# A graph network on one core: in the two passes of 32 columns the adjacency tiles become the stationary operand

## The chip, the cores and the metric

One core of one Trainium2 chip runs the whole kernel. The metric is the device time of one execution in microseconds. The kernel before took 3929.93 us (median of 3 runs, 3925.36 to 3936.12).

## The reference, cut to what matters

6250 nodes of 64 features and 206250 edges go through four layers, with a layer norm after each. The change lies in layer 1, two graph convolutions of 32 hidden features:

```
def gcn_conv(x, W, b, src, dst, n):
    h = x @ W                                   # 64 -> 32, then 32 -> 64
    deg = segment_sum(ones, dst) + 1.0
    dis = rsqrt(deg); norm = dis[src] * dis[dst]
    agg = segment_sum(h[src] * norm[:, None], dst)
    agg = agg + h * (dis * dis)[:, None]
    return agg + b
h = relu(gcn_conv(x, W1, b1)); return gcn_conv(h, W2, b2)
```

Layer 0 is a message layer with edge features, layer 2 an attention layer with a softmax over the edges of a node, layer 3 two convolutions of 64 features with batch norms. Output: the 6250 x 64 features.

## The kernel before, in words

Nodes stand in NB = 49 blocks of 128 (P). While the edges are first worked through (layer 0), the kernel also makes an adjacency matrix of fp8 counts: for each destination block a row of TILES = 50 tiles of 128 x 128 (the 50th tile holds edges that found no place in the others and is multiplied by the destination block's own rows), 6400 bytes a partition, stored in HBM as `adj`. In a tile the partition is the source node and the column the destination node.

A convolution is a pass over this matrix. There are four, n0 = 0 and 1 with tables of 32 columns (layer 1), n0 = 2 and 3 with 64 (layer 3). A pass goes through RANGES = 7 ranges of GROUP = 7 destination blocks, and q counts ranges over all passes. AR has 14 slots, two ranges of 7 tile rows. `sync_pass` (L1399) loads a range from SyncE's queue in seven transfers, and from q = 2 on waits until `a_used` says that range q - 2 has been collected. The first two ranges of pass 0 are loaded long before the pass begins.

`dve_pass` (L1456) makes the table on VectorE: `scale_of` (a peak over the partitions, one TensorE matmul for all of them), then T2 in fp16, for a table of 32 columns in three parts that add up to the fp32 value, with a column of ones that counts edges (96), zeros after it. Then it takes each range as it is weighed and runs `finish`: `finish0` (L1567) scales, adds the bias and applies relu; `finish1` (L1585) adds to X and does a layer norm, in which ScalarE takes one square root (`root`).

`pe_pass` (L1408): for each source block t, T2 is the stationary operand (128 x 128, fp16) and the adjacency tiles of the seven destination blocks move, 4 and 3 of them in two matmuls of 512 and 384 columns (L1421); the 50th tile is done per block (L1424). The sums come out by feature (partition) and node (column) in two PSUM banks. ScalarE copies them to OT (`act_pass`, L1450). TensorE then weighs (L1434): per destination block a fp32 matmul with OT stationary and a right side that adds the three parts (SUM32, 33 columns, pass 0) or adds them and multiplies by the weights (W12, the 32 x 64 matrix three times below each other, pass 1). The result is by node. Range k - 1 is weighed after range k is collected.

Every operation that goes through `do` makes VectorE wait for its end before the next. The order of the work is written out by hand for each engine; the semaphores `a_rows`, `a_used`, `turned_kept`, `weighed`, `weighed_taken` join them. The weights are loaded at the start from SyncE's queue (L2085 and around); TensorE waits for all W_LOADS of them, the biases behind them, before the message layer's linear product.

Of the kernel before, what the change touches and what calls it, by code (L numbers as in the profile page):

```python
# [9 lines left out]
ALU = mybir.AluOpType  # L10
ACT = mybir.ActivationFunctionType
AX = mybir.AxisListType.X

P = 128
# [1019 lines left out]
def gnn_kernel(nc, a, out):  # L1034
# [13 lines left out]
    with ctx:  # L1048
# [43 lines left out]
        SUM32 = sb("SUM32", [P, 33])  # L1092
        W12 = sb("W12", [P, D])
# [159 lines left out]
        W_LOADS = 13 + 3 + 10  # L1253
# [13 lines left out]
        PASS_W = (SUM32, W12, W31, W32)  # L1267
# [175 lines left out]

        def act_pass(act, n0, w):
            for k in range(RANGES):
                q = n0 * RANGES + k
                act.wait_ge(S("a_used"), q + 1)
                if q >= 2:
                    act.wait_ge(S("weighed"), q - 1)
                act.copy(OT[q % 2][:, :], ps[:, q % 2 * 2:q % 2 * 2 + 2, :].rearrange("p b n -> p (b n)")[:, 0:GROUP * P]).then_inc(S("turned_kept"), 1)  # L1450
                if w and k > 0:
                    root(act, w)
            if w:
                root(act, w)
# [51 lines left out]
        def pe_after_edges(pe):  # L1506
# [3 lines left out]
            pe_pass(pe, 0)  # L1510
            pe_total(pe, ps[:, 6, 0:2], oks[:, 6:8])
            pe_peak(pe)
            pe_pass(pe, 1)
# [13 lines left out]
        def act_after_edges(act):  # L1527
# [6 lines left out]
            act_pass(act, 0, 0)  # L1534
            act_pass(act, 1, GROUP)
# [12 lines left out]
        def dve_after_edges(dve):  # L1548
# [18 lines left out]
            def finish0(v, b0, nb):  # L1567
                h = LT32[:, b0:b0 + nb, :]
                do(CP(chk[:, b0:b0 + nb], v[:, :, 32]))
                TT(h, v[:, :, 0:32], over(disb[:, b0:b0 + nb], 32), ALU.mult).then_inc(S("weighed_taken"), 1)  # L1570
                dve.wait_ge(S("weighed_taken"), b0 // GROUP + 1)
                do(TT(h, h, row(bias[:, 2, 0:32], nb), ALU.add))
                do(STT(T32[:, b0:b0 + nb, :], h, 0.0, over(dis[:, b0:b0 + nb], 32), ALU.max, ALU.mult))
            dve_pass(dve, 0, T32, finish0)


# [15 lines left out]
            dve_pass(dve, 1, T32, finish1)  # L1592
# [409 lines left out]
        def _(sp):  # L2002
# [82 lines left out]
            for h in range(3):  # L2085
                load(W12[32 * h:32 * h + 32, :], a["L1_gnn_W2"], "loaded_w")
                n += 1
# [262 lines left out]
        def _(dve):  # L2350
# [6 lines left out]
            for t in (srcG, W11, WN, SUM32, W12):  # L2357
                do(dve.memset(t[:, :], 0.0))
# [132 lines left out]
            for h in range(3):  # L2491
                do(CP(SUM32[32 * h:32 * h + 32, 0:32], ident[32 * h:32 * h + 32, 32 * h:32 * h + 32]))
            do(dve.memset(SUM32[96:97, 32:33], 1.0))

# [41 lines left out]
```

## Time and profile before

| | |
|---|---|
| profiled execution | 3931.86 us, span 3930.0 us, mean granted clock 0.842 |
| busy share of the span | PE 72%, DVE 70%, ACT 47%, POOL 47% |
| pass 0, first to last collecting matmul | 2264.39 to 2407.31 us of the span |
| pass 1 | 2426.04 to 2568.48 us |
| passes 2 and 3 | from 3519.31 and from 3715.04 us |

The edge stage lasts to about 2180 us, then come the linear products and a layer norm, passes 0 and 1, the attention (about 2611 to 3480), and passes 2 and 3. Times in the rows are microseconds from the start of the span. PE is TensorE's matmuls, PEld its weight loads, DVE VectorE, ACT ScalarE, POOL GpSimd, SPq the queue of SyncE, which issues transfers. A matmul's record includes its way through the array, about 0.2 us, so records of a dense stream overlap. The granted clock 1.00 is 2.4 GHz and 0.50 is 1.2 GHz. Idle time of an engine that doesn't set the end costs nothing.

### The profile page before, as it was taken

What the parts mean: (1) busy time and instruction counts of PE and PEld (TensorE: products, weight loads), DVE (VectorE), ACT (ScalarE), POOL (GpSimd) and SP (SyncE); (2) the same over time, 40 slices, a digit from 0 to 9 for tenths busy, and PEclk for the clock granted to TensorE, in tenths of its full rate; (3) what the DMA queues carried; (4) which work ended last, traced back from release to release, by engine and by line L of the source; (5) the groups of instructions that cost most, each with busy time, mean ns of one, the idle gap of its engine ahead of it and who ended that gap; (6) DMA issues with size and microseconds to landing.
All of it is one profiled execution on the core that took longest, in us unless ns stands there. A gap on an engine that the chain in (4) does not pass through costs nothing.

```text
span 3930.0 us, 96535 instructions
## 1 busy us (share of the span) xinstructions
PE 2838.2 (72%) x39611; PEld 2306.0 (59%) x39611; DVE 2751.6 (70%) x4994; ACT 1836.3 (47%) x3573; POOL 1846.6 (47%) x2034
## 2 busy tenths in 40 slices
PE   3666666666666766666666598968999899839593
PEld 3555555555555555555554454558888888825251
DVE  4788887888887888887886601358888888870505
ACT  1466676766766767766666200024444444400000
POOL 4677777777777777777775000013333333300000
PEclk6799999999998999998997699977777777769796
DMA  7466656666656566666644355624444443427270
GB/s 178 161 219 237 231 197 231 219 235 230 223 195 243 208 237 232 218 205 245 210 164 147 152 221 221 261 91 162 148 151 162 162 151 148 153 117 291 119 290 20
DMA packets 224976, 754.83 MB, mean 192 GB/s; under 512 B 68653, under 2 KB 82797, under 8 KB 218264
## 3 DMA queue, kind: packets, MB, share of 16 engines
q1 hardware_dynamic: 171736, 690.67, 48.0%
q0 software_dynamic: 52800, 57.90, 5.0%
q8 instruction: 325, 5.32, 0.6%
q14 instruction: 115, 0.94, 0.1%
HBM read 433.12 MB, written 315.25 MB: 190 GB/s over the span
## 4 chain that ended last, share of the span: by engine, by line
PE 37%; DVE 21%; POOL 13%; DMA 10%; issue 9%; ACT 7%; SPq 2%; DVEq 0%; POOLq 0%; ACTq 0%
PE ps L1421 13%; POOL cells L2143 13%; DMA RB<-cells 5%; PE ps L1756 4%; DMA cells<-empty 3%; PE ps L1706 3%; PE ps L1747 2%; ACT TA L2311 2%; DVE r_hot L2428 2%; DVE hot L2429 2%; ACT MB L1799 2%; PE ps L2202 2%; DVE MB L1921 2%; PE ps L2206 2%; PE ps L2181 2%
## 5 line engine op out<-in xcount | busy, mean ns | idle before, releaser
L2143 POOL DMA_INDIRECT cells<-rows,idx x1628 | 1574.5, 967 | 552.9 <-issue 487.9
L2311 ACT ACTIVATE TA<-ps 128x512 fp8e4<-128x512 f32 x1225 | 676.1, 601 | 513.2 <-PE ps L2206 502.1
L2206 PE MATMUL ps<-hot,r_hot 128*128 128x256 fp8e4 x2450 | 421.3, 289 | 476.9 <-DVE hot L2429 456.0
L2206 PEld LDWEIGHTS ps<-hot,r_hot 128*128 128x128 fp8e4 x2450 | 201.4, 101 | 609.9 <-DVE hot L2429 534.3
L1421 PE MATMUL ps<-AR,T 128*128 128x512 fp8e4 (+1 forms) x2744 | 532.2, 356 | 34.8 <-DVEq L1279 34.8
L1838 POOL TENSOR_TENSOR step<-ext 50x129 f32<-50x129 f32 x49 | 54.2, 1105 | 1025.1 <-ACT ext L1807 1025.1
L2428 DVE TENSOR_TENSOR r_hot<-ps,RB 128x512 fp8e4<-128x512 f32 (+1 forms) x637 | 422.2, 663 | 151.8 <-DMA RB<-cells 147.8
L1421 PEld LDWEIGHTS ps<-AR,T 128*128 128x128 f16 x2744 | 270.6, 99 | 287.5 <-DVEq L1279 35.8
L2429 DVE TENSOR_TENSOR hot<-ps,RB 128x512 fp8e4<-128x512 f32 (+1 forms) x637 | 419.3, 658 | 0.0
L2308 ACT CAST TD<-ps 128x512 fp8e4<-128x512 f32 (+1 forms) x637 | 363.2, 570 | 56.6 <-PE ps L2202 20.0
L2202 PE MATMUL ps<-hot 128*128 128x128 fp8e4 x2450 | 252.3, 226 | 181.4 <-ACT TA L2311 176.3
L2440 DVE SCALAR_TENSOR_TENSOR Y<-ps,Y 128x512 f16<-128x512 f32 (+1 forms) x343 | 216.6, 632 | 196.9 <-ACT Y L2326 194.6
L1450 ACT COPY OT<-ps 128x896 f32<-128x896 f32 x28 | 25.3, 905 | 599.1 <-PE ps L1424 599.1
L1788 ACT COPY HK<-ps 128x476 f32<-128x476 f32 (+1 forms) x392 | 182.3, 521 | 261.9 <-PE ps L1706 255.5
L2181 PE MATMUL ps<-WE,xT 128*128 128x136 f32 (+1 forms) x1628 | 283.6, 313 | 12.3 <-ACT rows L2289 8.7
L2202 PEld LDWEIGHTS ps<-hot 128*128 128x128 fp8e4 x2450 | 153.9, 99 | 229.4 <-issue 215.9
L2224 PE MATMUL ps<-G,TA 128*128 128x64 f16 x4900 | 259.5, 197 | 9.7 <-DVE Y L2440 8.9
L2235 PE MATMUL ps<-Y,hot 128*128 128x129 f16 x2450 | 263.0, 231 | 1.2 <-DVE Y L2440 1.2
L2224 PEld LDWEIGHTS ps<-G,TA 128*128 128x128 fp8e4 x4900 | 238.5, 101 | 38.4 <-issue 14.9
L2181 PEld LDWEIGHTS ps<-WE,xT 128*128 128x128 f32 (+1 forms) x1628 | 236.8, 211 | 17.7 <-issue 12.0
L1756 PEld LDWEIGHTS ps<-MB,dh 128*128 128x128 fp8e4 x2450 | 224.6, 127 | 22.0 <-DVE MB L1921 18.6
L1756 PE MATMUL ps<-MB,dh 128*128 128x136 f16 x2450 | 229.2, 277 | 10.7 <-DVE MB L1921 6.1
(268 smaller groups left out, 4993.5 us busy)
## 6 DMA issues: line engine op xcount, KB each, us to landing
AR<-adj SPq DMA_DIRECT2D x196, 800.0 KB, 9.9
cells<-empty SPq DMA_DIRECT2D x49, 1750.0 KB
RB<-cells SPq DMA_DIRECT2D x49, 1750.0 KB, 7.8
xe<-edge_attr SPq DMA_DIRECT2D x73, 704.0 KB
d_hots<-hot SPq DMA_DIRECT2D x49, 800.0 KB
r_turned<-TA SPq DMA_DIRECT2D x49, 800.0 KB
adj<-TA SPq DMA_DIRECT2D x49, 800.0 KB
d_turned<-TD SPq DMA_DIRECT2D x49, 800.0 KB
```

The source lines that it names most:

```text
L1421: pe.matmul(ps[:, b0 + h, 0:(m1 - m0) * P].rearrange("p (m n) -> p m n", n=P), T2[:, t, :], AR[:, s0 + m0:s0 + m1, t * P:(t + 1) * P], sta ...
L1756: last = pe.matmul(ps[:, 6, 0:2 * KW_], dh[n % 3][:, t * P:(t + 1) * P], MB[n % 2][:, t, :, :].rearrange("p a f -> p (a f)"), start=t == 0 ...
L2143: g.indirect_dma_start(out=cells, out_offset=bass.IndirectOffsetOnAxis(ap=idx[c % 4][0:m, u:u + 1], axis=0), in_=rows[c % 4][0:m, u, :], i ...
L2181: last = pe.matmul(ps[0:n, 1, v * 136:(v + 1) * 136], xT[:, k, 0:n], WE[:, :], start=True, stop=True)
L2202: last = pe.matmul(ps_fill[f % 2][:, k * P:(k + 1) * P], d_hot[i % 2][:, t0 + k, :], ident8, start=True, stop=True)
L2206: last = pe.matmul(ps_fill[f % 2][:, at:at + 2 * P].rearrange("p (k n) -> p k n", k=2), r_hot[g % 3][:, k, :], ident_and(i % 2, t), start= ...
L2224: last = pe.matmul(ps_gat[m % 2][:, t - 2 * UNIT * (u // 2), :], TA[:, i % 2, 0, t * P:(t + 1) * P], G[:, q, half, :], start=half == 0, st ...
L2235: last = pe.matmul(ps_z, d_hot[i % 2][:, t, :], Y[m % 3][:, t - 2 * UNIT * (u // 2), :], start=t == 0, stop=t == TILES - 1, skip_group_che ...
L2308: act.copy(TD[:, i % 2, t0 * P:(t0 + n) * P], ps_fill[f % 2][:, 0:n * P], saturate=False).then_inc(S("fill_kept"), 1)
L2311: act.activation(TA[:, i % 2, :, t1 * P:(t1 + m) * P].rearrange("p k (t n) -> p t k n", n=P), ps_fill[f % 2][:, 0:2 * P * m].rearrange("p ...
L2428: TT(r_hot[g % 3][:, 0:n, :], at, RB[i % 2][:, t0:t0 + n, D + HEADS].unsqueeze(2).to_broadcast([P, n, P]), ALU.is_equal, saturate=False)
L2429: TT(d_hot[i % 2][:, t0:t0 + n, :], at, RB[i % 2][:, t0:t0 + n, D + HEADS + 1].unsqueeze(2).to_broadcast([P, n, P]), ALU.is_equal, saturat ...
```

## The change

T2 holds two parts (64 columns) and not three, and in pass 0 a 65th column of ones. In `pe_node_pass` an adjacency tile is the stationary operand and 65 (64) columns of T2 move; 50 such matmuls per destination block add up in PSUM, 350 for a range, all in one bank. The sums come out by node. VectorE adds the two parts with one reduction. In pass 0 `finish0` follows directly, without ScalarE or weighing. In pass 1 TensorE turns the seven blocks of a range with two transposes (4 and 3 blocks of 32 columns side by side), ScalarE copies the two, and TensorE multiplies them by W12, which now holds the weights four times along its diagonal (128 x 256): one matmul of 256 and one of 192 columns. Transposes of range k - 1 are issued after three blocks of range k, its weighing after five. Passes 2 and 3 stay. SUM32 is gone, W12 takes four small loads and not three.

```diff
--- before.py
+++ after.py
@@ -1089,8 +1089,7 @@
         WU = sb("WU", [P, D])
         W11 = sb("W11", [P, D])
         WN = sb("WN", [P, 2 * (D + 2 * HEADS)])
-        SUM32 = sb("SUM32", [P, 33])
-        W12 = sb("W12", [P, D])
+        W12 = sb("W12", [P, 4 * D])
         W31 = sb("W31", [P, D])
         W32 = sb("W32", [P, D])
         bias = sb("bias", [P, 11, D])
@@ -1250,7 +1249,7 @@
             return u.shape[1]
 
 
-        W_LOADS = 13 + 3 + 10
+        W_LOADS = 14 + 3 + 10
         cursor[0] = PHASE
         T2 = sb("T2", [P, NB, P], F16)
         cursor[0] += P * 0 + NB * D * 4
@@ -1264,7 +1263,7 @@
         RANGES = NB // GROUP
         T32 = T[:, :, :].rearrange("p b f -> p (b f)")[:, 0:NB * 32].rearrange("p (b f) -> p b f", b=NB)
         LT32 = LT[:, :, :].rearrange("p b f -> p (b f)")[:, 0:NB * 32].rearrange("p (b f) -> p b f", b=NB)
-        PASS_W = (SUM32, W12, W31, W32)
+        PASS_W = (None, None, W31, W32)
 
         done = [0]
         roots, peaks, sums_n = [0], [0], [0]
@@ -1440,6 +1439,97 @@
                 if k > 0:
                     weigh(k - 1)
             weigh(RANGES - 1)
+
+
+        def pe_node_pass(pe, n0):
+            w = 2 * 32 + (1 if n0 == 0 else 0)
+
+            def collect(k, ms):
+                q = n0 * RANGES + k
+                s0 = q % 2 * GROUP
+                if ms[0] == 0:
+                    pe.wait_ge(S(f"a_rows{q % 2}"), 16 * GROUP * (q // 2 + 1))
+                    if q >= 2:
+                        pe.wait_ge(S("sums_taken"), q - 1)
+                for m in ms:
+                    for t in range(TILES):
+                        last = pe.matmul(ps[:, q % 2, m * w:(m + 1) * w], AR[:, s0 + m, t * P:(t + 1) * P], T2[:, t if t < NB else k * GROUP + m, 0:w],
+                                         start=t == 0, stop=t == TILES - 1)
+                if ms[-1] == GROUP - 1:
+                    last.then_inc(S("a_used"), 1)
+
+            def turn_sums(k):
+                pe.wait_ge(S("sums_taken"), RANGES + k + 1)
+                if k >= 2:
+                    pe.wait_ge(S("turned_kept"), RANGES + k - 1)
+                pe.transpose(ps[:, 2 + k % 2, 0:P], T32[:, k * GROUP:k * GROUP + 4, :].rearrange("p b f -> p (b f)"), ident[:, :])
+                pe.transpose(ps[0:96, 2 + k % 2, P:2 * P], T32[:, k * GROUP + 4:(k + 1) * GROUP, :].rearrange("p b f -> p (b f)"), ident[:, :]).then_inc(S("sums_turned"), 1)
+
+            def weigh(k):
+                q = RANGES + k
+                pe.wait_ge(S("turned_kept"), q + 1)
+                if k >= 2:
+                    pe.wait_ge(S("weighed_taken"), q - 1)
+                pe.matmul(ps[:, 4 + q % 2, 0:4 * D], OT[q % 2][:, 0:P], W12[:, :], start=True, stop=True)
+                pe.matmul(ps[:, 4 + q % 2, 4 * D:GROUP * D], OT[q % 2][0:96, P:2 * P], W12[0:96, 0:3 * D], start=True, stop=True).then_inc(S("weighed"), 1)
+
+            pe.wait_ge(S("table_ready"), n0 + 2)
+            if n0 == 0:
+                pe.sem_inc(S("weighed"), RANGES)
+                for k in range(RANGES):
+                    collect(k, range(GROUP))
+                return
+            for k in range(RANGES):
+                collect(k, range(0, 3))
+                if k > 0:
+                    turn_sums(k - 1)
+                collect(k, range(3, 5))
+                if k > 0:
+                    weigh(k - 1)
+                collect(k, range(5, GROUP))
+            turn_sums(RANGES - 1)
+            weigh(RANGES - 1)
+
+        def act_node_pass(act):
+            act.sem_inc(S("turned_kept"), RANGES)
+            for k in range(RANGES):
+                q = RANGES + k
+                act.wait_ge(S("sums_turned"), k + 1)
+                if k >= 2:
+                    act.wait_ge(S("weighed"), q - 1)
+                act.copy(OT[q % 2][:, 0:P], ps[:, 2 + k % 2, 0:P])
+                act.copy(OT[q % 2][0:96, P:2 * P], ps[0:96, 2 + k % 2, P:2 * P]).then_inc(S("turned_kept"), 1)
+                if k > 0:
+                    root(act, GROUP)
+            root(act, GROUP)
+
+        def dve_node_pass(dve, n0, finish):
+            do, tell, TT, TS, STT, CP, over, row = dve_tools(dve)
+            peak, scale, back = scale_of(dve, T32.rearrange("p b f -> p (b f)"), PEAK)
+            w = 2 * 32 + (1 if n0 == 0 else 0)
+            if n0 == 0:
+                do(dve.memset(T2[:, :, 64:65], 1.0))
+            do(TS(T2[:, :, 0:32], T32, scale, None, ALU.mult))
+            do(STT(T2[:, :, 32:64], T32, scale, T2[:, :, 0:32], ALU.mult, ALU.subtract))
+            tell("table_ready")
+            do(TS(disb[:, :], dis[:, :], back, 1.0 / ONE8, ALU.mult, ALU.mult))
+            for k in range(RANGES):
+                q, b0 = n0 * RANGES + k, k * GROUP
+                dve.wait_ge(S("a_used"), q + 1)
+                v = ps[:, q % 2, 0:GROUP * w].rearrange("p (m f) -> p m f", m=GROUP)
+                if n0 == 0:
+                    do(CP(chk[:, b0:b0 + GROUP], v[:, :, 64]))
+                dve.tensor_reduce((LT32 if n0 == 0 else T32)[:, b0:b0 + GROUP, :], v[:, :, 0:64].rearrange("p m (a f) -> p m f a", a=2), AX, ALU.add).then_inc(S("sums_taken"), 1)
+                dve.wait_ge(S("sums_taken"), q + 1)
+                if n0 == 0:
+                    finish(None, b0, GROUP)
+                elif k > 0:
+                    dve.wait_ge(S("weighed"), q)
+                    finish(ps[:, 4 + (q - 1) % 2, 0:GROUP * D].rearrange("p (b f) -> p b f", b=GROUP), b0 - GROUP, GROUP)
+            if n0 == 1:
+                q = 2 * RANGES - 1
+                dve.wait_ge(S("weighed"), q + 1)
+                finish(ps[:, 4 + q % 2, 0:GROUP * D].rearrange("p (b f) -> p b f", b=GROUP), q * GROUP - NB, GROUP)
 
         def act_pass(act, n0, w):
             for k in range(RANGES):
@@ -1507,10 +1597,10 @@
             pe_linear(pe, "update")
             pe_linear(pe, "gcn11")
             pe_peak(pe)
-            pe_pass(pe, 0)
+            pe_node_pass(pe, 0)
             pe_total(pe, ps[:, 6, 0:2], oks[:, 6:8])
             pe_peak(pe)
-            pe_pass(pe, 1)
+            pe_node_pass(pe, 1)
             if HALF:
                 return
             pe_linear(pe, "attend")
@@ -1531,8 +1621,7 @@
             act_linear(act, "update")
             root(act, NB)
             act_linear(act, "gcn11")
-            act_pass(act, 0, 0)
-            act_pass(act, 1, GROUP)
+            act_node_pass(act)
             if HALF:
                 return
             act_linear(act, "attend")
@@ -1566,12 +1655,11 @@
 
             def finish0(v, b0, nb):
                 h = LT32[:, b0:b0 + nb, :]
-                do(CP(chk[:, b0:b0 + nb], v[:, :, 32]))
-                TT(h, v[:, :, 0:32], over(disb[:, b0:b0 + nb], 32), ALU.mult).then_inc(S("weighed_taken"), 1)
-                dve.wait_ge(S("weighed_taken"), b0 // GROUP + 1)
+                do(TT(h, h, over(disb[:, b0:b0 + nb], 32), ALU.mult))
                 do(TT(h, h, row(bias[:, 2, 0:32], nb), ALU.add))
                 do(STT(T32[:, b0:b0 + nb, :], h, 0.0, over(dis[:, b0:b0 + nb], 32), ALU.max, ALU.mult))
-            dve_pass(dve, 0, T32, finish0)
+            dve_node_pass(dve, 0, finish0)
+            tell("weighed_taken", RANGES)
 
 
             do(dve.tensor_reduce(oks[:, 6:7], chk[:, :], AX, ALU.add))
@@ -1589,7 +1677,7 @@
                 do(TT(x, x, t, ALU.add))
                 do(TT(x, x, row(bias[:, 3, :], nb), ALU.add))
                 layer_norm(dve, b0, nb)
-            dve_pass(dve, 1, T32, finish1)
+            dve_node_pass(dve, 1, finish1)
             if HALF:
                 tell("half")
                 return
@@ -2082,8 +2170,8 @@
                 ):
                     load(dst, src, "loaded_w")
                     n += 1
-            for h in range(3):
-                load(W12[32 * h:32 * h + 32, :], a["L1_gnn_W2"], "loaded_w")
+            for h in range(4):
+                load(W12[32 * h:32 * h + 32, D * h:D * h + D], a["L1_gnn_W2"], "loaded_w")
                 n += 1
             load(srcU[:, :], a["L0_gnn_U_W"], "loaded_w")
             for m, name in ((1, "key"), (2, "query")):
@@ -2354,7 +2442,7 @@
                 do(dve.memset(t[:, :], 0.0))
             do(dve.memset(srcI[:, (CHUNKS - 1) * U:NCOL], -P))
             do(dve.memset(dstI[:, (CHUNKS - 1) * U:NCOL], (NB - 1) * P))
-            for t in (srcG, W11, WN, SUM32, W12):
+            for t in (srcG, W11, WN, W12):
                 do(dve.memset(t[:, :], 0.0))
             do(dve.memset(X[:, NB - 1, :], 0.0))
             tell("zeroed")
@@ -2488,9 +2576,6 @@
                 for h in range(2):
                     lo, hi = D * h, D * h + D
                     do(dve.tensor_reduce(WN[lo:hi, 72 * h + col:72 * h + col + HEADS], wtmp[lo:hi, :].rearrange("p (h d) -> p h d", h=HEADS), AX, ALU.add))
-            for h in range(3):
-                do(CP(SUM32[32 * h:32 * h + 32, 0:32], ident[32 * h:32 * h + 32, 32 * h:32 * h + 32]))
-            do(dve.memset(SUM32[96:97, 32:33], 1.0))
 
             rel = flat_i.rearrange("p (c u) -> p c u", u=U)
             do(TT(rel, ih[:, :].rearrange("p (c u) -> p c u", u=U), over(lo_row[:, 0:CHUNKS], U), ALU.subtract))
```

## Rows read from the trace of the kernel before

**Rows 1.** Page, parts 1, 4 and 5: busy time, the chain by line, one group.

```profile
PE 2838.2 (72%) x39611; PEld 2306.0 (59%) x39611; DVE 2751.6 (70%) x4994; ACT 1836.3 (47%) x3573; POOL 1846.6 (47%) x2034
...
PE ps L1421 13%; POOL cells L2143 13%; DMA RB<-cells 5%; PE ps L1756 4%; DMA cells<-empty 3%; PE ps L1706 3%; PE ps L1747 2%; ACT TA L2311 2%; DVE r_hot L2428 2%; DVE hot L2429 2%; ACT MB L1799 2%; PE ps L2202 2%; DVE MB L1921 2%; PE ps L2206 2%; PE ps L2181 2%
...
L2224 PEld LDWEIGHTS ps<-G,TA 128*128 128x128 fp8e4 x4900 | 238.5, 101 | 38.4 <-issue 14.9
```

**Rows 2.** Chain of waits, 2240 to 2640 us: start, us, what.

```profile
2264.39 21.26 PE ps L1421 x98
...
2286.04 18.54 PE ps L1421 x98
...
2306.51 18.54 PE ps L1421 x98
...
2406.92 0.39 PE ps L1424 x7
2407.31 3.12 PE ps L1434 x28
...
2426.04 20.66 PE ps L1421 x98
...
2568.48 1.58 PE ps L1434 x14
2570.16 0.64 DVE Z L1587
...
2572.14 0.63 DVE nt L1390
...
2583.93 0.64 DVE X L1397
...
2591.86 0.74 PE ps L1313 x6
```

**Rows 3.** Stretches: from:to, length, PE, PEld, DVE, ACT, POOL busy, clock, DMA, GB/s.

```profile
2264.40:2285.70 21.30, 21.30 (x102) 10.52 (x103) 0.25 (x1) 0.00 (x0) 0.00 (x0) 0.88 0.00 1
2286.00:2410.40 124.40, 124.40 (x729) 70.60 (x726) 8.04 (x24) 6.33 (x7) 0.00 (x0) 1.00 0.71 282
```

**Rows 4.** DMA, 2286 to 2306 in 40 slices: busy tenths, GB/s.

```profile
DMA  0094999999999999999999999999994000100003
GB/s 0 0 154 179 371 410 410 435 422 422 422 410 435 461 410 422 422 448 410 410 435 435 410 422 410 422 410 435 422 422 192 0 0 0 33 0 0 0 0 51
```

**Rows 5.** Waits of SyncE's queue, 2180 to 2660: us, times, longest.

```profile
SPq L1406 <- PE ps L1424: 293.4, 12, 91.9
```

**Rows 6.** Timeline of TensorE, edge and attention stages: start, us, what.

```profile
1007.78 0.40 PE L2224 MATMUL ps<-G,TA 128*128 128x64 f16 x8
...
1010.37 0.40 PE L2235 MATMUL ps<-Y,hot 128*128 128x129 f16 x4
...
2709.61 2.67 PE L1737 MATMUL ps<-VB,dh 128*128 128x5 bf16 x100
```

**Rows 7.** Stretches of the attention; the last two: L1706's matmuls alone.

```profile
2611.00:2800.00 189.00, 164.62 (x3850) 156.84 (x3850) 152.72 (x262) 81.53 (x150) 63.32 (x90) 0.73 0.39 142
...
2611.60:2614.30 2.70, 2.70 (x52) 2.70 (x50) 0.50 0.00 0
...
2707.80:2709.60 1.80, 1.79 (x56) 1.79 (x56) 1.00 0.55 117
```

**Rows 8.** Timeline of VectorE, the table of pass 0.

```profile
2255.81 0.71 DVE L1465 MEMSET T<- 128x784 uint32 x1 [0.23 <-DVE nt L1363]
...
2256.90 1.84 DVE L1467 TENSOR_SCALAR T<-T,nt 128x1568 f16<-128x1568 f32 x1
2258.78 1.85 DVE L1468 SCALAR_TENSOR_TENSOR Z<-T,nt,T 128x1568 f32<-128x1568 f32 x1
2260.67 1.79 DVE L1469 CAST T<-Z 128x1568 f16<-128x1568 f32 x1
```

**Rows 9.** Timeline of SyncE's queue, weight loads at the start.

```profile
57.21 1.52 SPq L2004 DMA_DIRECT2D W<-L_gnn_W  x3
```

## The prediction

> **What bounds the kernel now.** One core runs one long chain of stages, so I read the page's shares first, then the chain of waits through the two passes that the change touches, then the stretches beside them. In the page TensorE is 72% busy, and the collecting matmuls of all four passes (L1421) are the largest single share of the chain that ended last, 13% [rows 1]. The chain shows what a pass is: 98 matmuls of a range in 18.54 us, the seven of L1424 in 0.39, then 14 matmul records of weighing in about 1.5 us, and the next range at once; from one range to the next it is 2306.51 - 2286.04 = 20.47 us [rows 2]. TensorE doesn't idle between 2286.0 and 2410.4 (124.40 us busy of 124.40, clock 1.00) [rows 3]. First collecting matmul to last: pass 0 from 2264.39 to 2406.92 + 0.39 = 2407.31, 142.9 us; pass 1 from 2426.04 to 2568.48, 142.4 us [rows 2]. Everything else in these stretches waits for TensorE. The transfers have slack: the 5.73 MB of one range (7 tiles of 128 x 6400 B) run at 410 to 435 GB/s with the engines 90% busy or more, and then stop [rows 4]. SyncE's queue waits for TensorE to give tiles back, 293.4 us in 12 waits [rows 5].
>
> **The change, part by part.**
>
> *The collecting matmuls.* Before, a range streams 49 x 896 + 7 x 128 = 44,800 columns. After, it is 7 x 50 = 350 matmuls of 65 columns (64 in pass 1), 22,750 columns, but each with a weight load of its own in place of 105. What such a pair costs stands in the edge stage: eight pairs of an fp8 128x128 weight load and 64 f16 columns in 0.40 us [rows 6]. A single such record lasts about 0.197 us (the rest is pipeline), so (0.40 - 0.197)/7 = 29 ns a pair. The attention stage gives 1.79/56 = 32 ns for 68 columns at full clock, and 2.70/52 = 52 ns at half clock [rows 7]. The floor for tiny ones is 2.67/100 = 27 ns [rows 6]. Two rows accumulating into the same place back to back do not stretch this: four of 129 columns take (0.40 - 0.22)/3 = 60 ns, which is their columns at 2.4 GHz and a few ns. I take 29.5 ns at full clock (ends 27 and 34) and 54 ns at half. One range is then 350 x 0.0295 = 10.3 us at full clock and 18.9 us at half.
>
> *The transfers then set the pace.* Range k+2's tiles may be requested only when range k has been collected. After the request at 2286.0, bytes flow from about 2287 to 2301.2 [rows 4]: 15.2 us from request to ready, of which 5.73 MB / 0.422 = 13.6 us is the transfer itself. With 20.5 us a range this was hidden; with 10.3 it isn't. While one buffer is collected the other's load is already queued, so successive ranges come 13.6 us apart, or (15.2 + c)/2 apart if that is more, c being the collecting time.
>
> *The clock.* After a pause TensorE starts slowly: the first 98 matmuls of the passes took 21.26 and 20.66 us in place of 18.54, a loss of 2.7 and 2.1 us, at a mean clock of 0.88 [rows 2, 3]. I give each pass 2.1 us for this at its start. Ranges that follow a wait of 1.5 to 5 us for their transfer may start at half clock too; I take 1.5 us for each, which mostly vanishes in the wait but counts in the last range.
>
> *Pass 0, first to last collecting matmul:* 10.3 + 2.1 = 12.4 for range 0; range 2 starts 15.2 later, 27.6; four more transfers at 13.6 give 82.0; the last range 10.3 + 1.5 = 11.8; sum 93.8, say 94. Against 142.9 this saves 49.
>
> *Pass 1* has the same sum and, per range, two fp32 transposes and two fp32 matmuls of 256 and 192 columns. Six of 144 columns took 0.74 us, 0.12 each [rows 2]; by their columns the two are some 0.2 and 0.16, and a transpose no more than 0.12 each: together 0.6 us, for 14 records at 1.58 before. c becomes 10.3 + 1.5 + 0.6 = 12.4, (15.2 + 12.4)/2 = 13.8, so four intervals cost 55.2 in place of 54.4, and the last range 12.4: 12.4 + 15.2 + 55.2 + 12.4 = 95.2. Against 142.4 it saves 47. New waits here: TensorE waits at the transposes for VectorE's reduction (0.65 us after a range ends, while three tiles of the next, 4.4 us, are collected) and at the weighing for ScalarE's two copies. Behind those waits stands only the rest of the range. ScalarE's copies of one range stand behind the square root of the finish two before; VectorE's finish of 7.2 us (two of them from 2570.16 to 2583.93 + 0.64 [rows 2], unchanged) plus reduction 0.65 (nearest row: 448 elements in 0.63) is under 13.6 even with a wait for that square root of 3 to 4 us. I cost these waits at nothing; the bound is under Rivals.
>
> *The table.* After the scale is known, the old kernel ran a memset, four VectorE operations and their gaps: from 2255.6 to the first matmul at 2264.39, 8.8 us. Of these 1.84 and 1.85 stay and the memset of 0.71 and two of 1.79 go, with their gaps [rows 8]. 4.8 us each pass, all on the chain: 9.6. In pass 0 a memset of one column comes (0.1), included.
>
> *The tails.* The finishes are the same before and after; what stands between the last collecting matmul and them changes. Pass 0: 3.12 us of weighing matmuls [rows 2] give way to about 0.3 to be seen and the reduction of 0.65: saves 2.2. Pass 1: 1.58 and 0.1 give way to the same 0.95: saves 0.7; the last transposes, copies and weighing lie beside the first of the two finishes.
>
> *The start.* One more weight transfer is issued (three took 1.52 us, 0.5 each [rows 9]) ahead of the biases for which TensorE waits: +0.5. The removed copies to SUM32 stood ahead of a VectorE wait for a transfer and give nothing.
>
> **Sum.** 49 + 47 + 9.6 + 2.2 + 0.7 - 0.5 = 108 us. The profiled execution took 3931.86 us (span 3930.0), so 3824; the median of the timed runs is 3929.93, 2 us lower, inside their spread of 11 us, so I leave 3824.
>
> **Where a rule of the Trainium skill speaks against it.** The trace has pairs with 129 columns at 60 ns [rows 6]. The Trainium skill, page "TensorE: Matmul & The Clock Gate", section "Back-to-back issue gap", says that a stream of load and matmul pairs sustains about 81 ns at 128 columns, since both set the spacing. By that figure for our pairs too, a range would be 28 us and both passes some 55 us longer than before. The rows don't agree with it.
>
> **Rivals.**
>
> *A, the weight load isn't hidden: slower.* A weight load is recorded at 101 ns [rows 1]. If 350 different tiles streamed from a buffer that DMA is filling made each pair wait for its load, a range is 350 x 0.101 = 35.4 us, a pass 248, and the sum 3932 + 105 + 110 - 12 = 4135. It decides from about 60 ns a pair (7 x 350 x 0.060 = 147, the old pass and what table and tails give back, less pass 1's 0.6 a range). Against it: 29 and 32 ns in rows 6 and 7 with exactly this kind of pair, the attention one with transfers running. 3%.
>
> *B, the clock stays at half through the passes.* A range is 18.9 us, no transfer is waited for, the passes 132 and 136: gains 10.6 + 6 + 12 = 29, 3903. For it: in the attention stage, TensorE busy 164.62 of 189 us, the clock averages 0.73 [rows 7]. Against it: these collecting stretches run densely for 10 us at a time, and waits are at most 5. 7%. The Trainium skill's section "HAM oscillation — how this bites in real kernels" of the same page describes this: waits for transfers between bursts make each burst start at half clock; the trace agrees for the long pauses, 21.26 against 18.54.
>
> *C, a middle: pairs at 32 to 34 ns or a clock of 0.73, transfers slower while TensorE reads more.* At 29.5/0.73 = 40 ns c = 14.1, intervals (15.2 + 14.1)/2 = 14.7, a pass 16 + 15.2 + 59 + 14 = 104: 3843. With transfers at 380 GB/s, 15.1 a range: + 7 a pass, 3838. 14%.
>
> *D, the new chain in pass 1 binds* (reduction, transposes, copies, root, weighing). If ScalarE's root stood before the copies that TensorE waits for, each range would pay about 3 to 5 us: + 30, 3854. 4%.
>
> *E, transfers faster than I think*, so TensorE binds at 10.3 to 10.9: passes of 75 and 79, 3787. Engines 90% busy in rows 4 speak against it. 1%.
>
> **Numbers.** The forecast has 71%, with its own range 3812 to 3838 (best: pairs of 27 ns, 435 GB/s and no half-clock parts, passes of 88 and 89; worst: pairs of 34, passes of 99 to 101). To leave out no more than 2 in 10 I take in C and D: 3806 to 3862. About 0.3%, 12 us, is what a measurement here tells from no change. Faster by more 0.95; within 0.02 (the weak end of B and of A); slower 0.03.
>
> **What would show it.** Collecting matmuls 27 to 34 ns apart; in both passes idle time of TensorE before every range from the third on, ended by the transfer into AR; first matmul to last 94 and 95 us; DMA engines busy without a break in the passes; table 4.0 us before the first matmul; TensorE's clock mostly 1.00 with half-clock parts at starts. Wrong if pairs are over 40 ns, if no transfer is waited for, or if waits inside pass 1 name VectorE or ScalarE.

## The result, and the profile after

The changed kernel took 3865.01 us (median of 4 runs, 3864.22 to 3866.94) against 3927.64 us before (4 runs, 3921.36 to 3936.12): a ratio of 0.984, 95% interval 0.982 to 0.986. Faster, as forecast, but by 63 us (1.6%) and not by 104; the time lies 3 us above the wider of the two ranges, 3806 to 3862. The profiled execution took 3864.72 us, its span 3862.8.

The page of the changed kernel, its parts 1, 3 and 4 (they answer to [rows 1]; the third line is a queue's packets, MB and share of the 16 engines):

```profile
PE 2703.0 (70%) x42887; PEld 2295.7 (59%) x42887; DVE 2751.0 (71%) x4996; ACT 1823.6 (47%) x3573; POOL 1845.1 (48%) x2034
...
q8 instruction: 350, 5.73, 0.6%
...
POOL cells L2231 15%; PE ps L1420 7%; DMA RB<-cells 5%; PE ps L1844 5%; PE ps L1456 3%; DMA cells<-empty 3%; PE ps L1794 3%; DVE r_hot L2516 2%; ACT TA L2399 2%; DVE hot L2517 2%; ACT MB L1887 2%; PE ps L1835 2%; DVE MB L2009 2%; DMA AR<-adj 2%; PE ps L2290 2%
```

The collecting matmuls of the two passes are now L1456 and 3% of the chain. New on it is the transfer of the tiles into AR, 2%. The instruction queue moved 5.73 MB in 350 packets, 16 KB each; this line becomes the key to the case. The same line of the kernel before:

```profile
q8 instruction: 325, 5.32, 0.6%
```

TensorE executes 3276 more matmuls than before, each with its weight load, so 6552 more instructions; they came with 25 more packets, one for each 262.

The chain of waits of the changed kernel through pass 0 (start, us, what; it answers to [rows 2]):

```profile
2254.62 12.89 PE ps L1456 x350
2267.53 0.32 SPq L1405
...
2271.37 15.08 DMA AR<-adj
2286.50 10.41 PE ps L1456 x283
2296.90 2.15 issue
2299.06 9.44 PE ps L1456 x255
2308.50 1.81 issue
2310.31 4.04 PE ps L1456 x128
2314.35 2.17 issue
```

The first range takes 12.89 us, its first 3.4 us at a granted clock of 0.50, as forecast. Range 2 waits for its tiles, as forecast. But inside the ranges stands something the forecast didn't have: again and again TensorE stops for some 2 us, and nothing in the trace releases it ("issue"). Between the gaps stand 255 and 128 pairs, so one or two times 128 pairs, which are 256 instructions.

All collecting matmuls of the changed kernel (forms, then what ended the idle time before them: us, times), and its stretches (from:to, length, PE, PEld, DVE, ACT, POOL busy, clock, DMA, GB/s), which answer to [rows 3]:

```profile
L1456 PEld LDWEIGHTS ps<-T,AR x4900: 95/98/136, 2254.6 to 2487.2; 128*128 128x128 fp8e4 x196
...
  issue: 62.5, 32
  DMA AR<-adj: 38.2, 12
```

```profile
2267.30:2366.90 99.60, 73.21 (x2107) 71.75 (x2103) 11.79 (x30) 0.00 (x0) 0.00 (x0) 0.89 0.87 341
2378.60:2487.40 108.80, 87.85 (x2486) 85.88 (x2486) 35.83 (x87) 3.29 (x17) 0.00 (x0) 0.90 0.71 282
```

The idle times count weight loads and matmuls each, so a gap stands there twice; read them for their proportion: more is lost to the unnamed gaps than to the tiles. TensorE's matmuls alone wait 6 times for the tiles in the two passes, not before each of the ten ranges for which the forecast had such a wait. The DMA engines are 87% and 71% busy, not 100%: the transfers are not the pace.

Stage by stage, from the first to the last record of each:

| stage | before, us | after, us | forecast | measured |
|---|---|---|---|---|
| up to the first collecting matmul | 2264.4 | 2254.6 | -4.3 | -9.8 |
| pass 0 | 142.9 | 112.1 | -49 | -30.8 |
| pause with the table of pass 1 | 18.7 | 11.9 | -7.0 | -6.8 |
| pass 1 | 142.4 | 108.8 | -47 | -33.6 |
| to the attention's first matmul | 43.1 | 42.2 | -0.7 | -0.9 |
| attention | 907.7 | 922.4 | 0 | +14.7 |
| passes 2 and 3, end | 410.7 | 410.7 | 0 | 0 |

The sum is -67.2, the difference of the spans. Table and tails came as worked out, as far as the pauses behind the passes show them. Three rows want a cause: the passes, the attention, in which no instruction was changed, and the start.

### The profile page after: what moved, and what is told of

The parts are those of the page before. It is cut to its first block, busy times and chain, and to the rows that moved or that the text cites. A ratio compares the mean times of both kernels' runs of the same rounds, so it can differ in the third digit from the quotient of the medians.

```text
span 3862.8 us, 103090 instructions
## 1 busy us (share of the span) xinstructions
PE 2703.0 (70%) x42887; PEld 2295.7 (59%) x42887; DVE 2751.0 (71%) x4996; ACT 1823.6 (47%) x3573; POOL 1845.1 (48%) x2034
## 3 DMA queue, kind: packets, MB, share of 16 engines
q8 instruction: 350, 5.73, 0.6%
## 4 chain that ended last, share of the span: by engine, by line
PE 33%; DVE 21%; POOL 15%; DMA 11%; issue 10%; ACT 7%; SPq 2%; DVEq 0%; POOLq 0%; ACTq 0%
POOL cells L2231 15%; PE ps L1420 7%; DMA RB<-cells 5%; PE ps L1844 5%; PE ps L1456 3%; DMA cells<-empty 3%; PE ps L1794 3%; DVE r_hot L2516 2%; ACT TA L2399 2%; DVE hot L2517 2%; ACT MB L1887 2%; PE ps L1835 2%; DVE MB L2009 2%; DMA AR<-adj 2%; PE ps L2290 2%
## 5 line engine op out<-in xcount | busy, mean ns | idle before, releaser
L1420 PE MATMUL ps<-AR,T 128*128 128x512 fp8e4 x1372 | 265.9, 356 | 15.7 <-DVEq L1278 15.7
L2312 PEld LDWEIGHTS ps<-G,TA 128*128 128x128 fp8e4 x4900 | 236.5, 101 | 37.2 <-issue 14.5
L2523 DVE SCALAR_TENSOR_TENSOR ps<-RB,scale_s,ps 128x512 f32<-128x512 f32 (+1 forms) x343 | 235.7, 687 | 0.0
L2009 DVE TENSOR_TENSOR MB<-HK,MB 128x1700 f16<-128x1700 f32 x98 | 189.2, 1931 | 60.2 <-ACT MB L1887 60.1
```

The lines of the kernel that those rows point to most:

```text
L1420: pe.matmul(ps[:, b0 + h, 0:(m1 - m0) * P].rearrange("p (m n) -> p m n", n=P), T2[:, t, :], AR[:, s0 + m0:s0 + m1, t * P:(t + 1) * P], sta ...
L2009: TT(MB[n % 2][:, lo:hi, 1, :], HK[n % 3][:, lo:hi, :], MB[n % 2][:, lo:hi, 0, :], ALU.subtract).then_inc(S("low_kept"), 1)
L2312: last = pe.matmul(ps_gat[m % 2][:, t - 2 * UNIT * (u // 2), :], TA[:, i % 2, 0, t * P:(t + 1) * P], G[:, q, half, :], start=half == 0, st ...
```

## The experiments

### The gaps: instructions, or TensorE itself?

Theory F: a block of instructions is brought by the same DMA engines as the tiles and comes late when these are busy. Rivals: G, the gaps belong to TensorE at this density; T, the transfers alone set the pace. First the tiles' traffic is taken away:

```diff
                 q = n0 * RANGES + k
+                if 2 <= q < 14:
+                    continue
```

> Leaves out: in passes 0 and 1 no adjacency tiles are loaded after the first two ranges, all ranges are collected from those; the sums are those of other tiles. The changed kernel took 112.3 and 108.8 us for its passes (first to last collecting matmul), with 15 gaps of 1.2 to 3.2 us in the middle of ranges that nothing in the trace explains, about one for every 128 pairs, and the 16 KB packets of the instruction queue near them. Theory F (instructions arrive late because their blocks share the DMA engines with the tiles): without tile traffic the gaps go, a range is 350 x 30.3 ns = 10.6 us, a pass about 76 to 78 us. Theory G (the gaps are TensorE's own, since it eats a block of 256 instructions in 3.9 us, faster than a block can be brought): gaps of about 2 us stay, 2 to 3 in a range, a pass 100 us or more. Theory T (only the transfers set the pace): gaps may stay or go, pass 76 to 90 us.

Then the traffic stays and the wait for it goes:

```diff
-AR[:, s0 + m, t * P:(t + 1) * P]
+AR[:, m % 2, t * P:(t + 1) * P]
...
+                u, slot = (g, g % 2) if g < 2 else (g - 2, 2 + (g - 2) % 12)
+                sp.dma_start(AR[:, slot, :].bitcast(F32), adj[g % NB])
```

> Leaves out: TensorE collects every range from two fixed slots, and the tiles go to twelve other slots that nobody reads, at the same points and in the same volume; the sums are those of other tiles. It keeps the traffic and takes away the wait for it. Theory F: the gaps stay (2 to 4 us in a range from the second on), range lengths 13 to 15 us as now, the waits before the ranges go: pass about 12.7 + 6 x 13.5 = 94 us. Theory T (the transfers alone set the pace, gaps are a side effect of waiting): gaps go, pass 76 to 80 us. Theory G as F here; the first experiment tells those two apart.

TensorE's timeline of the first, without traffic, pass 0 whole (start, us, what), and its stretches:

```profile
2258.53 75.63 PE L1458 MATMUL ps<-T,AR 128*128 128x65 f16 x2450 [5.03 <-DVEq L1278]
```

```profile
2258.50:2334.00 75.50, 75.47 (x2450) 75.50 (x2450) 12.03 (x31) 0.00 (x0) 0.00 (x0) 0.98 0.02 4
2345.80:2425.80 80.00, 79.97 (x2486) 79.14 (x2486) 35.87 (x87) 3.59 (x17) 0.00 (x0) 0.97 0.02 4
```

TensorE's timeline of the second, with traffic that it doesn't wait for:

```profile
2291.38 14.38 PE L1472 MATMUL ps<-T,AR 128*128 128x65 f16 x383 [2.98 <-issue]
2307.57 4.04 PE L1472 MATMUL ps<-T,AR 128*128 128x65 f16 x128 [1.81 <-issue]
2313.51 9.46 PE L1472 MATMUL ps<-T,AR 128*128 128x65 f16 x256 [1.90 <-issue]
2324.23 4.06 PE L1472 MATMUL ps<-T,AR 128*128 128x65 f16 x128 [1.27 <-issue]
```

and its stretches:

```profile
2256.80:2360.30 103.50, 84.35 (x2449) 83.30 (x2450) 12.00 (x31) 0.00 (x0) 0.00 (x0) 0.90 0.81 320
2372.00:2475.50 103.50, 86.36 (x2484) 84.10 (x2485) 35.86 (x87) 3.49 (x17) 0.00 (x0) 0.93 0.77 304
```

Without traffic there is not one gap: 2450 pairs in one run of 75.63 us, 30.3 ns a pair, clock 0.98 (total 3800.73 us, one run). G falls. With the traffic back and no wait for it, the gaps are back, after 128, 256 or 383 pairs, and each pass takes 103.5 us (total 3850.53, one run). T falls: taking away the wait gives back only 112.1 - 103.5 = 8.6 us of pass 0 and 5.3 us of pass 1 (against the repeat of the changed kernel below, 109 and 108 us, it is 5.5 and 4.7); 28 and 24 us come from the traffic being there. Part of those is the clock, 0.90 and 0.93 in place of 0.98 and 0.97: after the gap of 2.98 us above, the first 2.6 us ran at a granted clock of 0.50, which is 1.2 GHz, after the one of 1.90 the first 3 us at 0.63; after the one of 1.81 the clock stayed at 1.00. The forecast of F for this run, 94 us, was too low; the gaps and the half clock together cost 4 us a range and not 3.

A third cut at it keeps the traffic and the number of instructions and changes the density: the old layout, one tile a matmul.

```diff
-for h, (m0, m1) in enumerate(((0, 4), (4, GROUP))):
+for m in range(GROUP):
+    pe.matmul(ps[:, b0 + m // 4, m % 4 * P:(m % 4 + 1) * P], T2[:, t, :],
+              AR[:, s0 + m, t * P:(t + 1) * P], start=t == 0 and m % 4 == 0, stop=False, skip_group_check=True)
```

> Whole computation. The kernel before, its collecting matmuls of passes 0 and 1 cut to one tile each: 350 pairs of weight load and 128 columns a range, as many instructions and the same traffic as in the changed kernel, but 56 ns a pair in place of 30. Theory F with numbers (under tile traffic a block of 256 instructions comes 6.1 us after the last one at the earliest, 4.04 + 2.1): here a block lasts 7.2 us, so hardly a gap, a range 19.6 us and a pass 7 x 21.1 = 148 us, 5 us over the kernel before. Rival N (the number of instructions or the traffic as such makes gaps, whatever the density): 2 us for every 128 pairs here too, a pass 180 us.

TensorE's timeline of it:

```profile
2304.49 19.32 PE L1422 MATMUL ps<-AR,T 128*128 128x128 fp8e4 x343
2323.64 0.55 PE L1429 MATMUL ps<-AR,T 128*128 128x128 fp8e4 x7
2324.03 1.70 PE L1439 MATMUL ps<-SUM,OT 128*128 128x33 f32 x14
2325.57 19.32 PE L1422 MATMUL ps<-AR,T 128*128 128x128 fp8e4 x343
```

343 pairs in 19.32 us and not a gap in either pass (total 3942.37 us, one run). 128 of these pairs last 7.2 us, 128 of the new ones 3.9. The same number of instructions comes in time in the one and late in the other, with the same 5.73 MB moved in each range; as a range lasts longer, the DMA engines are 72% and 66% busy in the middle of the passes, against 81% and 77% in the run before this one. The passes are a little longer than the old ones, 147 and 146 us, since a pair has its own 2.5 ns beyond its columns (in the chain 19.15 us against 18.54 for a range). So in these runs the gaps need density and traffic together; neither alone made one.

Where the gaps stand also says what they are. In the changed kernel's pass 0 the first comes after 599 pairs, with the tiles handed back one by one (below) the first two after 343 and 599, with pass 1 backwards after 215 and 343: all are 87 plus a multiple of 128 pairs. A second execution of the changed kernel stopped after the same 599 pairs, and then, as the first, after 101 and 283 more. The instruction queue in the run without traffic, 2258 to 2334 us, which are the 2450 pairs of its pass 0:

```profile
q8 instruction: 19, 0.31, 1.7%
```

2450 pairs are 4900 instructions, and 4900 / 256 = 19.1: one packet for each 256 instructions. That these packets are the blocks, and that TensorE stands still in a gap because one of them is late, is an inference from their number, from their size, 5.73 MB / 350, and from the places of the gaps; no view names the wait itself. The Trainium skill, page "Runtime: NRT & Kernel Launch", section "Instruction fetch mechanics", says just that: instructions come in 16 KiB blocks of 256 through a DMA queue of the sequencer's own, at a cost that is mostly hidden. Size, number and queue agree with the trace; "mostly hidden" held with idle engines and at 56 ns a pair, and did not at 30 ns a pair with the engines 71 to 87% busy.

### Can the traffic be arranged better?

The slots handed back tile row by tile row and not seven at a time:

```diff
+        def sync_node_pass(sp, n0):
+            for g in range(n0 * NB, (n0 + 1) * NB):
+                if g >= 2 * GROUP:
+                    sp.wait_ge(S("a_used"), g - 2 * GROUP + 1)
+                sp.dma_start(AR[:, g % 14, :].bitcast(F32), adj[g % NB]).then_inc(S(AR_SEM[g % 14][0]), 16)
```

> Whole computation. The changed kernel with slots given back and waited for tile row by tile row (14 slots, a semaphore each) in passes 0 and 1, in place of seven at a time. Theory L (the loop request, landing, collecting, request bounds the pace: (17.7 + 14.5)/2 = 16.1 us a range): requests are spread, the waits before ranges vanish nearly all, a pass is its collecting time, 12.7 + 6 x 13.7 = 95 us at the present gaps, 14 to 17 us less than now in each pass, kernel 3833 to 3840. If the queue also gets shorter and with it the gaps: passes 85 to 90, kernel 3820. Theory T (transfers of 13.7 us a range bind): after the two preloaded ranges the pass cannot be shorter than 2.7 + 4 + 35 tiles x 1.96 + 1.5 = 77 us, so it says no more than 85 to 97. If neither holds: no change, 3865.

3857.62 us (4 runs, 3848.34 to 3863.44), ratio 0.982 (0.979 to 0.985): not to be told from the changed kernel, whose second series below went from 3847.61 to 3863.80. Passes 109.5 and 103.3 us, against 109 and 108 in the repeat of the changed kernel. The waits for tiles went, as theory L said, and what they had cost mostly came back as gaps: requests that are spread keep the engines busy from range 0 on (that one now took 16.7 us, 12.7 before). The last range of pass 1, with no more requests, has no gap. My 95 us were wrong because they kept the gaps fixed while changing what makes them.

Shorter packets, two transfers of 3200 bytes a partition for each row:

> Whole computation. The ring of tile rows, each row now loaded by two transfers of 3200 bytes a partition in place of one of 6400. Without tile traffic there was no gap at all and the passes took 75.4 and 79.8 us, with traffic that nobody waits for 103.5 and 103.5, in the ring 109.5 and 103.3. Theory D (a block of instructions waits on its DMA engine behind the packets already taken up, by their number): with packets half as long it waits half as long, the gaps shrink from about 2 us to 1 or less, passes 90 to 98 us. Rival V (it waits by volume, or in any other way that packets do not change): gaps and passes as in the ring, 100 to 112.

3852.43 us (one run), passes 105.9 and 103.4. TensorE's unnamed waits in the collecting matmuls are 33.7 us in 22, the longest 2.6, against 38.0 in 23 in the ring. D falls: halving the packets doesn't halve the lateness.

Less traffic: pass 1 backwards, beginning with the two ranges that are still there.

```diff
+                    if j < 2 * GROUP:
+                        continue
+                    sp.wait_ge(S("a_used"), NB + j - 2 * GROUP + 1)
+                    block = (RANGES - 1 - j // GROUP) * GROUP + j % GROUP
```

> Whole computation. The ring, and pass 1 goes through its ranges backwards, beginning with the two whose tiles still lie in the buffer: 14 of its 49 tile rows are not loaded again, so none is loaded in the last 14 blocks of pass 0 nor in the pause. Theory F (traffic delays the instructions): the last range of pass 0, 17.6 us in the ring, takes 10.6 to 12, the first of pass 1 14.2 -> 12, passes 103 and 100, kernel about 3848 to 3852 against 3857.6 for the ring. If traffic in those stretches does not matter: the ring's time.

3844.64 us (4 runs, 3836.34 to 3847.37), ratio 0.979 (0.977 to 0.981). The last range of pass 0 now runs without traffic, in TensorE's timeline the second line, 573 pairs without a gap:

```profile
2330.58 4.01 PE L1478 MATMUL ps<-T,AR 128*128 128x65 f16 x127 [0.47 <-issue]
2337.59 19.07 PE L1478 MATMUL ps<-T,AR 128*128 128x65 f16 x573 [2.99 <-issue]
```

The range took 10.62 us in place of 17.6, as F says; the first of pass 1 stayed at 14.0, since its own requests begin with its first tile; F had forecast 12 there. Passes 104.2 and 101.1, together 7.5 us less than in the ring; the rest of the 13 us between the two medians is not theirs: in the profiles the stretch before pass 0 is some 6 us and the attention 3 us shorter than in the ring's, for reasons that the next section tells.

### The attention, in which nothing was changed

TensorE's waits in the attention, 2620 to 3380 us (us, times, longest), of the kernel before and then of the changed one:

```profile
PE ps L1706 <- issue: 19.6, 13, 2.1
```

```profile
PE ps L1794 <- issue: 27.8, 15, 2.9
```

The same unnamed gaps stood there before the change, and are more after it. With those at the other lines of this stage they are 20.0 us before and 35.2 after, in these 760 us: 15 us, which is the whole lengthening of the attention. If they are late blocks, it matters where in the program a block begins; 64 idle increments move that by a quarter of a block.

```diff
+            for _ in range(64):
+                pe.sem_inc(S("idle_steps"), 1)
             pe_linear(pe, "attend")
             pe_attention(pe)
```

> Whole computation. The changed kernel with 64 increments of an unused semaphore in TensorE's program between pass 1 and the attention, where it waits for VectorE: a quarter of a 16 KB block of instructions. The attention stage, in which no instruction was changed, took 922.4 us after the change and 907.7 before (first L1794 matmul to the first collecting matmul of pass 2), with 22 gaps of about 2 us in place of 13. Theory A (where the blocks of instructions begin decides how often one is late): its time moves by 5 to 15 us, up or down. Theory S (something lasting, such as where the buffers lie, makes it slower): 920 to 925 again, 20 or more gaps.

> Whole computation. The kernel before with the 64 idle increments ahead of the attention. In the changed kernel they moved the attention stage from 922.6 to 911.4 us; in five kernels it has taken 907.9, 922.6, 920.2, 920.1 and 924.9. Theory A (the place of the block limits in the program matters): it moves from 907.9 by 5 us or more. Theory S (something in the layout of the buffers of the changed kernel): it stays at 905 to 910.

Whether such numbers vary from one execution to the next was open, so the same programs were profiled again, and another shift taken:

> The kernel before once more, unchanged, for its stages. Its attention took 907.9 us in the first profile and 922.2 with 64 idle increments; from the end of the edges to pass 0 it took 86.7 us, and 74.7 with the increments, which come only later. Theory R (both vary from one execution to the next, with the clock and with what comes together): other values than 907.9 and 86.7 can show up here, 905 to 925 and 74 to 87. Theory A (the program decides): attention 907 to 909 again.

> The changed kernel once more, unchanged. Theory R: its attention, 922.6 us in the first profile, can come out anywhere in 905 to 925, the stretch before pass 0 at 75.5 or 82, and its times spread like those of the kernel before (over 20 us). Theory A: attention 922 to 924 and total 3864 to 3867 again. The passes take 112 and 109 us by both, within 3.

> Whole computation. The changed kernel with 128 idle increments, half a block of instructions. Theory A: the attention takes a third value, between 905 and 925, which alone cannot be told from R; with the two repeats above it shows how far equal programs agree and unequal ones differ. Passes 112 and 109 within 4 by both.

First source-row matmul of the attention to first collecting matmul of pass 2, and time from the last matmul of the edges to pass 0:

| kernel | attention, us | unnamed waits of TensorE, 2620 to 3380, us | edges to pass 0, us |
|---|---|---|---|
| before | 907.9 | 20.0 | 86.7 |
| before again | 907.6 | 19.5 | 80.3 |
| before + 64 increments | 922.2 | 33.7 | 74.7 |
| changed | 922.6 | 35.2 | 75.6 |
| changed again | 922.4 | 35.7 | 75.5 |
| changed + 64 | 911.4 | 22.9 | 75.5 |
| changed + 128 | 923.2 | 34.9 | 75.9 |
| backwards ring | 921.7 | 34.4 | 75.4 |
| backwards ring + 64 | 907.2 | 21.4 | 70.2 |

Equal programs agree to 0.3 us in the attention and a shift of 64 moves it by 11 to 15, in either direction, and the unnamed waits with it; a shift of 128 moved it by 0.6. The other kernels of this document took 914 to 925. R falls for the attention. That the place of the blocks does it shows in where TensorE stops. Gaps of 0.8 us or more in the first 140 us of the stage, counted in matmuls from its first:

| kernel | gap after so many matmuls |
|---|---|
| before, and again | 2017 |
| before + 64 | 971, 2366, 2746 |
| changed, and again | 929, 1309, 1689 |
| changed + 64 | 1657, 2038 |
| changed + 128 | 2006, 2386 |

Equal programs stop at the same matmul. In the changed kernel gaps stand 380 or 381 matmuls apart, so the next place after 1689 would be about 2070, with no gap there; 64 increments bring the places 1689 and 2070 to 1657 and 2038, 32 pairs or 64 instructions earlier, and 128 bring 2070 to 2006, 64 pairs earlier. In the kernel before, 2366 is 381 behind 1985, and 1985 is 2017 less 32. So A stands: the limits of the blocks move with the increments, and the kernel before happened to lie well. Which of the limits get a gap, no run here explains. TensorE's waits with the 64 increments, of the changed kernel and of the backwards ring, same stretch:

```profile
PE ps L1796 <- issue: 22.3, 14, 2.7
```

```profile
PE ps L1819 <- issue: 18.7, 13, 2.5
```

The stretch before pass 0 is another matter: it differs between executions of one program, 86.7 and 80.3. It contains TensorE's linear products, and it goes with their clock, for which the trace names no cause. The stretch in the first profiles of the kernel before and after:

```profile
2178.00:2264.00 86.00, 40.85 (x224) 40.30 (x224) 52.91 (x65) 16.58 (x30) 0.00 (x0) 0.56 0.38 153
```

```profile
2179.00:2254.00 75.00, 34.46 (x228) 33.60 (x225) 48.49 (x62) 16.60 (x30) 0.00 (x0) 0.63 0.44 178
```

Clock 0.56 against 0.63: some 5 us of the 9.8 gained there belong to the execution, not to the change. Between 2180 and 2246 us the three profiles of the kernel before ran at 0.50, 0.63 and 0.68, with 86.7, 80.3 and 74.7 us to pass 0; kernels with the new table at 0.51 (the ring), 0.64 and 0.68, with 82, 75.6 and 70.2. At like clocks they are 4.5 to 5 us apart, the table's gain as forecast. With the clock go up to 12 us between executions; the runs of the kernel before spread by 15.

The changed kernel again took 3861.15 us (4 runs, 3847.61 to 3863.80; ratio 0.983, 0.980 to 0.985), its passes 109 and 108 us in place of 112.1 and 108.8; with 128 increments 3868.39 (one run; the increments themselves cost some 5 us ahead of the attention), with 64 3845.63 (one run), the kernel before with 64 3931.98 and again 3923.33 (one each).

### The best version

> Whole computation. The ring with pass 1 backwards and the 64 idle increments ahead of the attention. Theory A: attention 908 to 914 in place of 921.7, kernel 3832 to 3837, 10 us under the 3844.6 without them. Theory R: within 4 us of 3844.6.

3824.57 us (4 runs, 3822.35 to 3827.34), ratio 0.974, interval 0.972 to 0.976: 40 us under the changed kernel, 20 under the backwards ring without the increments. Attention 907.2 and passes 102.8 and 100.1. A had forecast 10 us. In the profiles the attention alone gave 14.5, the passes 2.4, and the stretch before pass 0, 70.2 us here, another 5.2, which the increments don't touch and which goes with the clock of the execution.

## Why the forecast missed

- *Pairs at 29.5 ns*: right, 30.3 with 65 columns (2450 in 75.63 less the slow start) and 29.2 with 64 (250 in 7.29 us of pass 1 without traffic). The weight load is hidden, and rival A falls; nothing near the 60 ns from which A decides appeared at full clock. The Trainium skill, page "TensorE: Matmul & The Clock Gate", section "Back-to-back issue gap", has 81 ns for a pair at 128 columns; here 343 such pairs took 19.32 us, 56 ns each.
- *Collecting time of a range* (10.3, or 11.8 with half clock; 12.4 in pass 1): this is the step that failed. In the changed kernel ranges 1 to 6 of pass 0 took 13.8, 15.2, 15.9, 13.9, 17.0 and 13.9 us. I took the pair's price from short stretches of other stages and had no term for instructions coming late; in the two passes TensorE's matmuls lost 28.6 us to such gaps, and more to the half clock behind some of them. The evidence was there: in TensorE's timeline of the kernel before, a few lines below one of [rows 6], source-row matmuls of the attention, pairs as dense as the new ones, start after 1.81 us of "issue". I passed over it:

```profile
2714.44 1.77 PE L1706 MATMUL ps<-KN,rt 128*128 128x68 f16 x28 [1.81 <-issue]
```

- *Request to landing 15.2 us*: too short. Range 2 was requested at 2267.53 and had landed at 2271.37 + 15.08 = 2286.45, 18.9 us. A part was a misreading of [rows 4], where the bytes thin out before the last of them lands: in the kernel before the last transfer of this range was issued at 2289.2 and landed 13.0 us later, 16.2 us after the request. The rest is the issuing, which takes longer now (3.9 us from the first to the last transfer, 3.1 before), and the last transfer itself, 15.1 us. Issue to landing, min/median/max of one transfer in pass 0, before and after:

```profile
DMA to landing us min/median/max: 4.2/8.7/14.1
```

```profile
DMA to landing us min/median/max: 4.4/10.1/15.3
```

- *The transfers set the pace, 13.6 us*: wrong for most ranges. With 18.9 for the loop and c near 15 the other bound that I named, (18.9 + 15)/2 = 17, is the larger, and the four distances from range 2 to 6 are 16.6 us in the mean. Pass 0 in the forecast's terms: first range +0.5, request to landing +3.7, four distances 4 x 3.0 = +12, last range +2.0: 18 us.
- *Half clock at the starts*: right in kind (the first range 12.89 us, forecast 12.4), too small in sum, since every gap may bring another such part.
- *New waits of pass 1 at nothing*: nearly right. The waits of TensorE that name ScalarE or VectorE in it are two, 1.3 us together; rival D falls. The weighing in the middle of a range shows as 0.84 us and the transposes as some 0.25, where I put 0.6 for both.
- *Table 9.6, tails 2.9*: right, the pauses came out as -6.8 and -0.9, and from the scale to the first collecting matmul it is now 4.3 and 3.9 us in place of 8.8.
- *All else unchanged*: wrong by 14.7 us, the attention, through the place of its blocks.
- *The start*: 5.5 us better than forecast, by the clock of that execution.

The terms together: +18 and +14 in the passes, +15 in the attention, -5 at the start give, before rounding, the 41 us between 3824 and 3865. None of the rivals had late instructions. D's 3854 came nearest in size, with a cause that cost 1.3 us; of C's terms a lower mean clock (0.88 and 0.90 in the two passes) and slower transfers were there, but neither made the gaps.

## What to carry to other kernels

A change that makes an engine's instructions short and many is paid in instructions as well: count them per microsecond, and ask what brings them. Where 256 instructions last 3.9 us while the DMA engines are some 80% busy, gaps of about 2 us came at many blocks, and where they last 7.2 us, at none; look in the profile before for idle time of "issue" in the densest stages, and cut traffic before rearranging it. And when a kernel's times stand within a per cent, let one version with a few idle instructions tell how much the place of the blocks is worth before a gain or a loss is ascribed to a change.

## What the runs showed that I had not expected

Dense pairs of weight load and matmul run without a break for 75 us when no tiles are moved, and need 103.5 us in place of 75.5 when they are, even to slots nobody reads. 64 idle increments moved an untouched stage of 908 to 922 us by 11 to 15 us, in three programs, and the places at which it stops by exactly the 64 instructions. Why halving the packets leaves the lateness as it is, and how long a block waits at which engine, no run here shows; that remains open.
